# One chip, eight cross-attentions: plain fp32 projections, the stacks cleared by VectorE, and contiguous loads

## The chip, the cores and the metric

The kernel runs on the eight cores of one Trainium2 chip, each on its own: core b computes batch b, and no core waits for another. A core has TensorE (PE, with its weight loads listed as PEld), VectorE (DVE), ScalarE (ACT), GpSimd (POOL) and SyncE (SP, which here only issues DMAs). The metric is the device time of the slowest core, in microseconds (us).

## The reference

For each of 8 batches, x (512 x 256) attends to a context (512 x 256) with 16 heads of 16 dimensions, all in fp32:

```python
Q = (query @ Wq.T + bq).reshape(B, Sq, 16, 16).transpose(0, 2, 1, 3)
K = (key_value @ Wk.T + bk) ...      # the same shape
V = (key_value @ Wv.T + bv) ...
attn = softmax(einsum('bhqd,bhkd->bhqk', Q, K) / sqrt(16))
context = einsum('bhqk,bhkd->bhqd', attn, V) ...      # heads back side by side
y = context @ W_o.T + b_o + query
return (y - mean(y)) / sqrt(var(y) + 1e-5) * ln_gamma + ln_beta
```

## The kernel before

x and the context come transposed: 256 features as C = 2 halves of 128 partitions (`xT[:, 0]`, `xT[:, 1]`, `cT` alike), 512 rows each. The weights of Q and K come as four blocks of 128 output columns, named Q0, K0, K1, Q1; block 0 serves head groups 0 and 1, block 1 groups 2 and 3 (four heads a group).

Numbers are kept nearly at fp32 by splitting: a value is written as a high part in fp32r (TensorE's one-pass format) and a rest, also fp32r, and a product is the sum of three fp32r products: high by high, rest by high, high by rest. So each operand loaded gets a `high` (a cast) and a `rest` (a subtraction): VectorE makes the high parts of W_Q0, x half 0 and W_K1 and all rests, ScalarE the other high parts. `project(n)` then runs six products of 128 x 512 for each block, `project_v(t)` six of 128 x 256 for each of four V tiles.

A projected block is split again: ScalarE writes `high_part(n)` (with the bias), VectorE `rest_part(n)`. SP and GpSimd then copy these by DMA into the stacks `q_stack` and `k_stack`, three terms each, in which 16 dimensions of a head and its terms fill 64 partitions; one fp32r product of 64 x 512 then gives a score block. The unused quarter of the stacks must be zero, so GpSimd clears both stacks for each of the four groups at the start (eight memsets of 128 x 1024) and sets the ones beside V; each clear counts up `stacks_cleared`, for which `stack_group(g)` waits.

Then 32 score steps run: TensorE computes scores (`score(s)`), ScalarE their exponentials (`probs`), TensorE multiplies them with V and ones (`attend(n)`), VectorE divides, and after the last group comes the output product with W_o, the residual, the layer norm and three stores.

What sets the order: each engine runs a list written out by hand and waits on semaphores. VectorE's list begins with the clear of the warm-up operand, W_Q0's cast and rest, x half 0, the other rests, then the four `rest_part`. TensorE's begins with seven warm-up products (`keep_warm`), Q0, K0, K1, Q1, three V tiles, the first scores. SP's queue holds nine loads in the order W_Q0, x 0, x 1, W_K0, context 0, context 1, W_K1, W_Q1, W_V, then V's bias, then the copies of groups 0 and 1, constants, W_o, group 2, the residual, group 3. GpSimd loads the bias of Q and K, clears, then issues its share of the copies. ScalarE's first activation brings its table load with it.

Of the kernel before, what the change touches and what calls it, by code (L numbers as in the profile page):

```python
# [48 lines left out]
WARM_UP = 7  # L49
# [21 lines left out]
AS_THEY_COME = [(c, w, d) for c in range(C) for w, d in ((0, 0), (1, 0), (0, 1))]  # L71
RESTS_LAST = sorted(AS_THEY_COME, key=lambda product: product[1])
PROJECTION = {Q0: AS_THEY_COME, K0: AS_THEY_COME, K1: RESTS_LAST, Q1: RESTS_LAST}
# [4 lines left out]
def cross_attention(nc, x_t, ctx_t, x_rows, w_qk, w_v, w_o, qk_bias_in, v_bias_in, o_bias_in, gamma_in, beta_in,  # L78
                    consts_in, out):
    with ExitStack() as stack:  # L80
# [21 lines left out]
        qk_w_hi, qk_w_lo = sb("qk_w_hi", [P, 4, C, P], F32R), sb("qk_w_lo", [P, 4, C, P], F32R)  # L102
        v_w, v_w_hi, v_w_lo = sb("v_w", [P, C, D]), sb("v_w_hi", [P, C, D], F32R), sb("v_w_lo", [P, C, D], F32R)
        o_w, o_w_hi, o_w_lo = sb("o_w", [P, C, D]), sb("o_w_hi", [P, D], F32R), sb("o_w_lo", [P, D], F32R)
        cT, cT_hi, cT_lo = sb("cT", [P, C, S]), sb("cT_hi", [P, C, S], F32R), sb("cT_lo", [P, C, S], F32R)
        xT, xT_hi, xT_lo = sb("xT", [P, C, S]), sb("xT_hi", [P, C, S], F32R), sb("xT_lo", [P, C, S], F32R)
# [28 lines left out]
        minus_half = sb("minus_half", [P, 1])  # L135
        rstd = sb("rstd", [P, T])
# [18 lines left out]
        loaded, high_ready, rest_ready = [[sem(f"{n}_{what}") for n in operands] for what in ("loaded", "high", "rest")]  # L155
# [31 lines left out]

        def split(n):

            if n in (X0, X1):  # L190
                return [t[:, n - X0] for t in (xT, xT_hi, xT_lo)]
            if n in (CTX0, CTX1):
                return [t[:, n - CTX0] for t in (cT, cT_hi, cT_lo)]
            if n == W_V:
                return [t[:].rearrange("p c d -> p (c d)") for t in (v_w, v_w_hi, v_w_lo)]
            which = {W_Q0: Q0, W_K0: K0, W_K1: K1, W_Q1: Q1}[n]
            return [t[:, which].rearrange("p c d -> p (c d)") for t in (qk_w, qk_w_hi, qk_w_lo)]
# [31 lines left out]
        def _(sp):  # L229
# [21 lines left out]
            load(qk_w[:, Q0], w_qk[:, Q0], loaded[W_Q0])  # L251
            load(xT[:, 0], x_t[:, 0], loaded[X0])
            load(xT[:, 1], x_t[:, 1], loaded[X1])
            load(qk_w[:, K0], w_qk[:, K0], loaded[W_K0])
            load(cT[:, 0], ctx_t[:, 0], loaded[CTX0])
            load(cT[:, 1], ctx_t[:, 1], loaded[CTX1])
            load(qk_w[:, K1], w_qk[:, K1], loaded[W_K1])
            load(qk_w[:, Q1], w_qk[:, Q1], loaded[W_Q1])
# [29 lines left out]
        def _(pe):  # L288
            def products(bank, left, right):

                for c in range(C):
                    (l_hi, l_lo), (r_hi, r_lo) = left(c), right(c)
                    yield bank, l_hi, r_hi, c == 0, False
                    yield bank, l_lo, r_hi, False, False
                    yield bank, l_hi, r_lo, False, c == C - 1

            def project(n):

                weights, data = WEIGHTS[n], X0 if n in (Q0, Q1) else CTX0
                weight_parts, data_parts = (qk_w_hi, qk_w_lo), (xT_hi, xT_lo) if n in (Q0, Q1) else (cT_hi, cT_lo)  # L300
                for i, (c, w, d) in enumerate(PROJECTION[n]):

                    if n in (Q0, K0) and w == 0:
                        pe.wait_ge((high_ready, rest_ready)[d][data + c], 1)
                    if d == 0 and c == 0:
                        pe.wait_ge((high_ready, rest_ready)[w][weights], 1)
                    last = nc.tensor.matmul(qk_bank[n], weight_parts[w][:, n, c], data_parts[d][:, c], start=i == 0,  # L307
                                            stop=i == C * TERMS - 1)
                last.then_inc(projected, 1)

            def project_v(t):

                bank = pv[:, t // 2, t % 2 * D:(t % 2 + 1) * D]
                rows = slice(t * P, (t + 1) * P)
                if t == 0:
                    pe.wait_ge(high_ready[W_V], 1)
                    pe.wait_ge(rest_ready[W_V], 1)
                for bank, lhs, rhs, start, stop in products(
                        bank, lambda c: (cT_hi[:, c, rows], cT_lo[:, c, rows]),
                        lambda c: (v_w_hi[:, c], v_w_lo[:, c])):  # L320
                    last = nc.tensor.matmul(bank, lhs, rhs, start=start, stop=stop)  # L321
                if t % 2:
                    last.then_inc(v_projected, 1)
# [165 lines left out]
        def _(act):  # L489
            def high(n):  # L490
                whole, hi, _ = split(n)
                act.wait_ge(loaded[n], 16)
                nc.scalar.copy(hi, whole).then_inc(high_ready[n], 1)  # L493

# [46 lines left out]
        def _(dve):  # L541
            def high(n):
                whole, hi, _ = split(n)
                dve.wait_ge(loaded[n], 16)
                nc.vector.tensor_copy(hi, whole).then_inc(high_ready[n], 1)  # L545
# [315 lines left out]
```

## Time and profile before

| | us |
|---|---|
| median of 3 runs | 66.15 (66.01 to 66.37) |
| profiled execution, its own time | 66.45 |
| its span, first to last instruction (core 0, the slowest) | 64.7 |
| spans of the other cores | 63.5 to 64.5 |
| TensorE busy | 48.2 (74%) |
| VectorE busy | 40.5 (63%) |
| ScalarE busy | 38.1 (59%) |
| GpSimd busy | 17.9 (28%) |
| HBM read | 3.35 MB |

The span has three stages. Up to 23 us inputs are loaded, split, projected and stacked; from 23 to 53 us TensorE and ScalarE run the score steps; the rest is the output, the layer norm and the stores. An engine's busy time counts an instruction from its start to its end, whether it works or is held up inside. The profile gives the clock that was granted to TensorE as a share of 2.4 GHz: 1.00 is 2.4 GHz, 0.50 is 1.2 GHz.

### The profile page before, as it was taken

The page shows a single profiled execution, that of the slowest core. Times are in us where ns is not written, and L with a number is a line of the kernel's source. Part 1 is how long each engine was busy: PE and PEld are TensorE (multiplying, and loading weights), DVE is VectorE, ACT ScalarE, POOL GpSimd, SP SyncE. Part 2 cuts the span into 40 slices and gives each one's busy share as a digit, 9 for nine tenths or more (in the row PEclk, how much of TensorE's full clock was granted, in tenths as well). Part 3 has the DMA queues.
Part 4 walks back from the last instruction along what each step waited for, and adds up shares of the span by engine and source line. Part 5 has one row for each costly group of instructions (what it writes and reads, how often), then busy time and mean ns, then how long its engine had stood idle before and what let it go on. Part 6 is the DMA issues. An engine that isn't in the chain of part 4 may idle for free.

```text
span 64.7 us, 1172 instructions; the slowest of 8 cores (63.5 to 64.7 us)
## 1 busy us (share of the span) xinstructions
PE 48.2 (74%) x327; PEld 24.9 (39%) x327; DVE 40.5 (63%) x82; ACT 38.1 (59%) x51; POOL 17.9 (28%) x28
## 2 busy tenths in 40 slices
PE   0891000799999777999999999999999989990000
PEld 0320000677878654233333232223455447960000
DVE  2079999994286806930688998888453265697000
ACT  0000198004394049999999999999999980532000
POOL 1999994001254840000004900000000000354000
PEclk9999999999999999999999999999999999999955
DMA  0296996000568899788798540000000000005410
GB/s 0 81 103 216 267 367 262 3 0 0 129 146 224 237 245 275 156 272 196 130 319 245 97 69 0 0 0 0 10 0 0 0 0 10 0 10 165 153 32 10
DMA packets 4572, 7.16 MB, mean 111 GB/s; under 512 B 720, under 2 KB 2256, under 8 KB 4560
## 3 DMA queue, kind: packets, MB, share of 16 engines
q1 hardware_dynamic: 4144, 5.97, 36.0%
q0 software_dynamic: 416, 1.05, 5.5%
q8 instruction: 5, 0.08, 0.6%
q14 instruction: 7, 0.06, 0.5%
HBM read 3.35 MB, written 0.52 MB: 60 GB/s over the span
## 4 chain that ended last, share of the span: by engine, by line
PE 35%; issue 16%; ACT 15%; DVE 14%; DMA 9%; ACTq 1%; POOL 1%; DVEq 0%; POOLq 0%; SPq 0%
ACT probs L524 14%; DVE qk_w_hi L545 11%; PE scores L353 9%; PE pv L371 9%; PE scores L307 8%; DMA k_stack<-k_parts 6%; DMA qk_w<-w_qk 4%; PE scores L411 2%; PE scores L404 2%; DVE k_parts L555 1%; ACT k_parts L500 1%; PE pv L384 1%; POOL rstd L770 1%; PE pv L404 1%; DVE result L706 1%
## 5 line engine op out<-in xcount | busy, mean ns | idle before, releaser
L524 ACT ACTIVATE probs<-scores 128x1024 f32<-128x1024 f32 x32 | 29.4, 1200 | 2.8 <-PE scores L353 2.8
L353 PE MATMUL scores<-q_stack,k_stack 64*128 64x512 f32 (+1 forms) x80 | 14.2, 418 | 1.1 <-DMA k_stack<-k_parts 0.7
L371 PE MATMUL pv<-probs,v_ones 128*32 128x512 f32 x96 | 12.8, 605 | 0.0
L353 PEld LDWEIGHTS scores<-q_stack,k_stack 64*128 64x128 f32 x80 | 7.2, 184 | 13.9 <-issue 13.4
L545 DVE CAST qk_w_hi<-qk_w 128x256 fp32r<-128x256 f32 x2 | 7.3, 3653 | 1.8 <-DMA qk_w<-w_qk 1.8
L770 POOL TENSOR_TENSOR rstd<-var,minus_half 128x1 f32<-128x1 f32 x4 | 2.2, 556 | 19.9 <-ACT squares L506 19.9
L307 PE MATMUL scores<-xT_hi,qk_w_hi 128*128 128x512 f32 x4 | 2.2, 546 | 6.7 <-DVE xT_hi L545 6.7
L493 ACT ACT_TABLE_LOAD x1 | 1.3, 1283 | 7.9 <-DMA xT<-x_t 7.9
L598 DVE STREAM_TRANSPOSE turned<-pv 128x512 f32<-128x512 f32 (+1 forms) x5 | 3.0, 606 | 4.4 <-PE pv L384 3.0
L797 POOL TENSOR_TENSOR residual<-residual,o_bias 128x1024 f32<-128x1024 f32 x1 | 2.4, 2374 | 11.4 <-DMA residual<-x_rows 11.4
L425 PE MATMUL pv<-warm 128*128 128x512 bf16 x7 | 3.1, 627 | 1.9 <-DVE warm L714 1.9
L384 PE MATMUL pv<-probs,v_ones 128*32 128x256 f32 x64 | 4.3, 384 | 0.2 <-ACT probs L524 0.2
L609 DVE TENSOR_TENSOR context<-turned,recip 128x256 f32<-128x256 f32 (+1 forms) x5 | 4.0, 799 | 0.5
L782 POOL DMA_DIRECT2D q_stack<-q_parts x4 | 2.1, 534 | 6.8 <-ACT q_parts L500 6.8
L307 PEld LDWEIGHTS scores<-xT_hi,qk_w_hi 128*128 128x128 f32 x4 | 1.0, 248 | 7.8 <-issue 7.7
L789 POOL MEMSET q_stack<- 128x1024 f32 x4 | 3.9, 970 | 0.0
L790 POOL MEMSET k_stack<- 128x1024 f32 x4 | 3.9, 970 | 0.0
L500 ACT ACTIVATE q_parts<-scores,qk_bias 128x512 fp32r<-128x512 f32 x2 | 1.4, 689 | 4.2 <-PE scores L307 4.2
L371 PEld LDWEIGHTS pv<-probs,v_ones 128*32 128x32 f32 x96 | 1.9, 108 | 2.7 <-issue 2.5
L563 DVE TENSOR_TENSOR v_ones<-pv,v_bias 128x512 f32<-128x512 f32 x2 | 1.4, 692 | 2.4 <-PE pv L321 2.3
L782 POOL DMA_DIRECT2D k_stack<-k_parts x4 | 2.1, 528 | 2.0 <-ACT k_parts L500 2.0
L500 ACT ACTIVATE k_parts<-scores,qk_bias 128x512 fp32r<-128x512 f32 x2 | 1.4, 689 | 1.9 <-PE scores L307 1.9
(91 smaller groups left out, 77.7 us busy)
## 6 DMA issues: line engine op xcount, KB each, us to landing
q_stack<-q_parts SPq DMA_DIRECT2D x8, 128.0 KB, 3.5
k_stack<-k_parts SPq DMA_DIRECT2D x8, 128.0 KB, 3.3
qk_w<-w_qk SPq DMA_DIRECT2D x4, 128.0 KB, 6.1
xT<-x_t SPq DMA_DIRECT2D x2, 256.0 KB, 5.7
cT<-ctx_t SPq DMA_DIRECT2D x2, 256.0 KB, 6.4
q_stack<-q_parts POOLq DMA_DIRECT2D x4, 128.0 KB, 3.6
k_stack<-k_parts POOLq DMA_DIRECT2D x4, 128.0 KB, 4.1
residual<-x_rows SPq DMA_DIRECT2D x1, 512.0 KB, 5.6
```

The lines of the kernel that those rows point to most:

```text
L307: last = nc.tensor.matmul(qk_bank[n], weight_parts[w][:, n, c], data_parts[d][:, c], start=i == 0, stop=i == C * TERMS - 1)
L353: last = nc.tensor.matmul(scores[:, s % RING, bank, col:col + q1 - q0], k_stack[rows_of(head), head // 2, kt * P:(kt + 1) * P], q_stack[ro ...
L371: last = nc.tensor.matmul(pv[LANES * j:LANES * (j + 1), g % 2, :], v_ones[:, kt, GROUP * g + j, :], probs[:, n % PROBS, j, :], start=kt == ...
L384: last = nc.tensor.matmul(context_bank(g, q0, q1)[LANES * j:LANES * (j + 1)], v_ones[:, kt, GROUP * g + j, :], probs[:, n % PROBS, 2 * par ...
L425: nc.tensor.matmul(pv[:, 0, :], warm[:, 0:P], warm[:], start=True, stop=True)
L500: nc.scalar.activation(hi, qk_bank[n], ACT.Identity, bias=bias).then_inc(part_high, 1)
L524: nc.scalar.activation(probs[:, n % PROBS, 2 * part:2 * part + 2, :], scores[:, s % RING], ACT.Exp, scale=SCORE_SCALE).then_inc(probs_read ...
L545: nc.vector.tensor_copy(hi, whole).then_inc(high_ready[n], 1)
L609: nc.vector.tensor_tensor(context[:, b0:b1, r:r + DK], turned[:, b0:b1, 0:DK], recip[:, b0:b1].unsqueeze(2).to_broadcast([P, b1 - b0, DK]) ...
L782: pool.dma_start(*term(g, t, of_q)).then_inc(done[g], 16)
L789: nc.gpsimd.memset(q_stack[:, pairs].bitcast(F32), 0.0).then_inc(stacks_cleared, 1)
L790: nc.gpsimd.memset(k_stack[:, pairs].bitcast(F32), 0.0).then_inc(stacks_cleared, 1)
```

## The change

TensorE now multiplies the loaded fp32 operands as they are (`project`, `project_v`): two plain fp32 products for a block instead of six in fp32r, two for a V tile. All `high` and `rest` of loaded operands are gone, and with them their tiles and semaphores. `high_part`, `rest_part` and the stacks stay as they are. VectorE clears the stacks instead of GpSimd, right behind its first memset and ahead of the four `rest_part`; GpSimd keeps the ones. ScalarE begins with an exponential of one column, which brings the table load. Twelve warm-ups run instead of seven. The host lays out W_q/W_k, x and context so that each load reads one block of consecutive bytes of DRAM; the destinations and the bytes of each load stay the same.

```diff
-WARM_UP = 7
+WARM_UP = 12
...
-            load(qk_w[:, Q0], w_qk[:, Q0], loaded[W_Q0])
-            load(xT[:, 0], x_t[:, 0], loaded[X0])
+            load(qk_w[:, Q0], w_qk[Q0], loaded[W_Q0])
+            load(xT[:, 0], x_t[0], loaded[X0])
...
-                weights, data = WEIGHTS[n], X0 if n in (Q0, Q1) else CTX0
-                weight_parts, data_parts = (qk_w_hi, qk_w_lo), (xT_hi, xT_lo) if n in (Q0, Q1) else (cT_hi, cT_lo)
-                for i, (c, w, d) in enumerate(PROJECTION[n]):
...
-                    last = nc.tensor.matmul(qk_bank[n], weight_parts[w][:, n, c], data_parts[d][:, c], start=i == 0,
-                                            stop=i == C * TERMS - 1)
+                data, landed = (xT, X0) if n in (Q0, Q1) else (cT, CTX0)
+                pe.wait_ge(loaded[WEIGHTS[n]], 16)
                 for c in range(C):
+                    if n in (Q0, K0):
+                        pe.wait_ge(loaded[landed + c], 16)
+                    last = nc.tensor.matmul(qk_bank[n], qk_w[:, n, c], data[:, c], start=c == 0, stop=c == C - 1)
...
+                    pe.wait_ge(loaded[W_V], 16)
+                for c in range(C):
+                    last = nc.tensor.matmul(bank, cT[:, c, t * P:(t + 1) * P], v_w[:, c], start=c == 0, stop=c == C - 1)
...
-            for n in (X1, W_K0, CTX0, CTX1):
-                high(n)
+
+            act.wait_ge(power_ready, 1)
+            nc.scalar.activation(first_exp[:], minus_half[:], ACT.Exp)
             high_part(Q0)
             high_part(K0)
-            high(W_Q1)
-            high(W_V)
...
             nc.vector.memset(warm[:], 0.0).then_inc(warm_ready, 1)
-            for n in (W_Q0, X0):
-                high(n)
-                rest(n)
...
+            for g in range(GROUPS):
+                pairs = slice(g * SLOTS, (g + 1) * SLOTS)
+                for stacks in (q_stack, k_stack):
+                    nc.vector.memset(stacks[:, pairs].bitcast(F32), 0.0).then_inc(stacks_cleared, 1)
             rest_part(Q0)
...
-            for g in range(GROUPS):
-                pairs = slice(g * SLOTS, (g + 1) * SLOTS)
-                nc.gpsimd.memset(q_stack[:, pairs].bitcast(F32), 0.0).then_inc(stacks_cleared, 1)
-                nc.gpsimd.memset(k_stack[:, pairs].bitcast(F32), 0.0).then_inc(stacks_cleared, 1)
-                if g == 0:
-                    nc.gpsimd.memset(v_ones[:, :, :, DK:2 * DK], 1.0).then_inc(ones_ready, 1)
+            nc.gpsimd.memset(v_ones[:, :, :, DK:2 * DK], 1.0).then_inc(ones_ready, 1)
...
-    w_qk = np.stack([rows_in(part.T) for part in (q_w[0], k_w[0], k_w[1], q_w[1])], axis=1)
+    w_qk = np.stack([rows_in(part.T) for part in (q_w[0], k_w[0], k_w[1], q_w[1])], axis=0)
```

The start of VectorE's list before, up to the rest of the first Q block (`q_parts`); `warm` is the warm-ups' operand, `_hi` and `_lo` are high parts and rests of loaded operands:

```order
L714 MEMSET warm 128x512
L545 CAST qk_w_hi<-qk_w 128x256 [waits w_q0_loaded]
L550 TENSOR_TENSOR qk_w_lo<-qk_w,qk_w_hi 128x256 [waits w_q0_high]
L545 CAST xT_hi<-xT 128x512 [waits x0_loaded]
L550 TENSOR_TENSOR xT_lo<-xT,xT_hi 128x512 [waits x0_high]
L550 TENSOR_TENSOR xT_lo<-xT,xT_hi 128x512 [waits x1_high]
L550 TENSOR_TENSOR qk_w_lo<-qk_w,qk_w_hi 128x256 [waits w_k0_high]
L550 TENSOR_TENSOR cT_lo<-cT,cT_hi 128x512 [waits ctx0_high]
L550 TENSOR_TENSOR cT_lo<-cT,cT_hi 128x512 [waits ctx1_high]
L545 CAST qk_w_hi<-qk_w 128x256 [waits w_k1_loaded]
L555 SCALAR_TENSOR_TENSOR q_parts<-scores,qk_bias,q_parts 128x512 [waits part_high]
```

The same start of VectorE's list in the changed kernel, up to the rests of the projected blocks:

```order
L667 MEMSET warm 128x512
L672 MEMSET q_stack 128x1024
L672 MEMSET k_stack 128x1024
L672 MEMSET q_stack 128x1024
L672 MEMSET k_stack 128x1024
L672 MEMSET q_stack 128x1024
L672 MEMSET k_stack 128x1024
L672 MEMSET q_stack 128x1024
L672 MEMSET k_stack 128x1024
L508 SCALAR_TENSOR_TENSOR q_parts<-scores,qk_bias,q_parts 128x512 [waits part_high]
L508 SCALAR_TENSOR_TENSOR k_parts<-scores,qk_bias,k_parts 128x512 [waits part_high] x2
```

Nine instructions that wait for loads or casts left the list ahead of `q_parts`; eight clears, which wait for nothing, came in.

TensorE's list before, behind the warm-ups, from the first product of Q0 to the last of K0 (`_high` and `_rest` in a wait name the splits of a loaded operand):

```order
L307 MATMUL scores<-xT_hi,qk_w_hi 128x512 [waits x0_high,w_q0_high]
L307 MATMUL scores<-xT_hi,qk_w_lo 128x512 [waits w_q0_rest]
L307 MATMUL scores<-xT_lo,qk_w_hi 128x512 [waits x0_rest]
L307 MATMUL scores<-xT_hi,qk_w_hi 128x512 [waits x1_high]
L307 MATMUL scores<-xT_hi,qk_w_lo 128x512
L307 MATMUL scores<-xT_lo,qk_w_hi 128x512 [waits x1_rest]
L307 MATMUL scores<-cT_hi,qk_w_hi 128x512 [waits ctx0_high,w_k0_high]
L307 MATMUL scores<-cT_hi,qk_w_lo 128x512 [waits w_k0_rest]
L307 MATMUL scores<-cT_lo,qk_w_hi 128x512 [waits ctx0_rest]
L307 MATMUL scores<-cT_hi,qk_w_hi 128x512 [waits ctx1_high]
L307 MATMUL scores<-cT_hi,qk_w_lo 128x512
L307 MATMUL scores<-cT_lo,qk_w_hi 128x512 [waits ctx1_rest]
```

TensorE's list in the changed kernel, from the warm-ups to the first scores (`scores<-q_stack,k_stack`):

```order
L394 MATMUL pv<-warm 128x512 x11
L281 MATMUL scores<-xT,qk_w 128x512 [waits w_q0_loaded,x0_loaded]
L281 MATMUL scores<-xT,qk_w 128x512 [waits x1_loaded]
L281 MATMUL scores<-cT,qk_w 128x512 [waits w_k0_loaded,ctx0_loaded]
L281 MATMUL scores<-cT,qk_w 128x512 [waits ctx1_loaded]
L281 MATMUL scores<-cT,qk_w 128x512 [waits w_k1_loaded]
L281 MATMUL scores<-cT,qk_w 128x512
L281 MATMUL scores<-xT,qk_w 128x512 [waits w_q1_loaded]
L281 MATMUL scores<-xT,qk_w 128x512
L290 MATMUL pv<-v_w,cT 128x256 [waits w_v_loaded]
L290 MATMUL pv<-v_w,cT 128x256 x5
L322 MATMUL scores<-q_stack,k_stack 128x512 [waits k_stacked_0,k_stacked_pool_0,q_stacked_0,q_stacked_pool_0]
```

The waits for splits are waits for loads now, and a block has two products instead of six.

## Rows read from the trace of the kernel before

**Rows 1.** Chain of waits, core 0: start us, length us, what.

```profile
1.07 2.40 DMA qk_w<-w_qk
...
3.56 7.03 DVE qk_w_hi L545
...
11.70 5.47 PE scores L307 x12
...
17.26 0.70 ACT k_parts L500
...
18.05 0.76 DVE k_parts L555
...
18.88 3.68 DMA k_stack<-k_parts
22.55 0.46 issue
23.01 0.51 PE scores L353 x2
...
24.53 1.03 ACT probs L524
...
55.63 0.43 PE scores L411 x2
```

**Rows 2.** Timeline, core 0: start, length, engine, line, operation, out<-in, count, idle before.

```profile
1.24 0.48 DVE L714 MEMSET warm<- 128x512 bf16 x1 [1.24 <-PEq L811]
...
1.87 3.15 PE L425 MATMUL pv<-warm 128*128 128x512 bf16 x7 [1.87 <-DVE warm L714]
...
3.56 7.02 DVE L545 CAST qk_w_hi<-qk_w 128x256 fp32r<-128x256 f32 x1 [1.83 <-DMA qk_w<-w_qk]
...
7.89 1.28 ACT L493 ACT_TABLE_LOAD   x1 [7.89 <-DMA xT<-x_t]
...
9.46 0.97 POOL L790 MEMSET k_stack<- 128x1024 f32 x1
...
14.30 0.28 DVE L545 CAST qk_w_hi<-qk_w 128x256 fp32r<-128x256 f32 x1
...
17.54 0.39 PE L307 MATMUL scores<-cT_hi,qk_w_hi 128*128 128x512 f32 x1
...
17.77 0.40 PE L307 MATMUL scores<-cT_lo,qk_w_hi 128*128 128x512 f32 x1
```

**Rows 3.** Stretches, core 7: length, PE, PEld, DVE, ACT, POOL, PEclk, DMA share, GB/s.

```profile
5.00:11.00 6.00, 0.03 (x1) 0.00 (x0) 5.90 (x2) 2.92 (x4) 5.44 (x7) 0.78 0.86 209
11.00:15.00 4.00, 3.29 (x8) 2.60 (x9) 3.49 (x8) 0.91 (x2) 0.00 (x0) 0.50 0.15 56
```

**Rows 4.** Tile cT, core 0: issues (duration ns, first and last start us), landings.

```profile
L231 SPq DMA_DIRECT2D cT<-ctx_t x2: 432/432/432, 2.9 to 3.4; - x2
...
DMA to landing us min/median/max: 6.3/6.4/6.5
```

**Rows 5.** Tile cT, core 6: landings.

```profile
DMA to landing us min/median/max: 7.8/7.9/8.0
```

**Rows 6.** Spans and mean granted clock of cores.

```profile
core 0: 64.7 us, clock 0.976
...
core 6: 64.5 us, clock 0.971
```

**Rows 7.** Timeline of TensorE, core 6: the first scores.

```profile
22.66 0.73 PE L353 MATMUL scores<-q_stack,k_stack 64*128 64x512 f32 x4 [0.72 <-DMA k_stack<-k_parts]
```

**Rows 8.** Stretches, core 0, columns as in rows 3.

```profile
3.46:5.20 1.74, 1.56 (x4) 0.30 (x2) 1.64 (x1) 0.00 (x0) 1.74 (x3) 1.00 1.05 90
8.60:9.90 1.30, 0.00 (x0) 0.00 (x0) 1.30 (x1) 1.29 (x3) 1.30 (x3) 1.00 1.09 401
```

**Rows 9.** Timeline of TensorE, core 7: the first short product.

```profile
15.26 0.39 PE L307 MATMUL scores<-cT_lo,qk_w_hi 128*128 128x512 f32 x1
```

**Rows 10.** DMA issues: out<-in, engine, operation, count, KB, us to landing.

```profile
qk_bias<-qk_bias_in POOLq DMA_DIRECT2D x1, 2.0 KB, 5.6
```

More of the change, by code:

```diff
@@ L154, in cross_attention @@
         operands = ("w_q0", "x0", "x1", "w_k0", "ctx0", "ctx1", "w_k1", "w_q1", "w_v")
-        loaded, high_ready, rest_ready = [[sem(f"{n}_{what}") for n in operands] for what in ("loaded", "high", "rest")]
+        loaded = [sem(f"{n}_loaded") for n in operands]
         o_w_loaded = sem("o_w_loaded")
@@ L186, in cross_attention @@
         out_rows = out.rearrange("(t p) d -> p t d", p=P)
[L188 to L197, printed above, removed]
         def parts_of(n):
@@ L248, in stack_group @@
                     sp.dma_start(*term(g, t, False)).then_inc(k_stacked[g], 16)
-            load(qk_w[:, Q0], w_qk[:, Q0], loaded[W_Q0])
-            load(xT[:, 0], x_t[:, 0], loaded[X0])
[L253 to L258, printed above, removed]
+            load(qk_w[:, Q0], w_qk[Q0], loaded[W_Q0])
+            load(xT[:, 0], x_t[0], loaded[X0])
+            load(xT[:, 1], x_t[1], loaded[X1])
+            load(qk_w[:, K0], w_qk[K0], loaded[W_K0])
+            load(cT[:, 0], ctx_t[0], loaded[CTX0])
+            load(cT[:, 1], ctx_t[1], loaded[CTX1])
+            load(qk_w[:, K1], w_qk[K1], loaded[W_K1])
+            load(qk_w[:, Q1], w_qk[Q1], loaded[W_Q1])
             load(v_w[:], w_v, loaded[W_V])
@@ L288, in _, with project @@
         def _(pe):
-            def products(bank, left, right):
+            def project(n):
+                data, landed = (xT, X0) if n in (Q0, Q1) else (cT, CTX0)
+                pe.wait_ge(loaded[WEIGHTS[n]], 16)
                 for c in range(C):
[L292 to L297, printed above, removed]
-                weights, data = WEIGHTS[n], X0 if n in (Q0, Q1) else CTX0
-                weight_parts, data_parts = (qk_w_hi, qk_w_lo), (xT_hi, xT_lo) if n in (Q0, Q1) else (cT_hi, cT_lo)
-                for i, (c, w, d) in enumerate(PROJECTION[n]):
[L303 to L306, printed above, removed]
-                    last = nc.tensor.matmul(qk_bank[n], weight_parts[w][:, n, c], data_parts[d][:, c], start=i == 0,
-                                            stop=i == C * TERMS - 1)
+                    if n in (Q0, K0):
+                        pe.wait_ge(loaded[landed + c], 16)
+                    last = nc.tensor.matmul(qk_bank[n], qk_w[:, n, c], data[:, c], start=c == 0, stop=c == C - 1)
                 last.then_inc(projected, 1)
@@ L313, in project_v @@
                 bank = pv[:, t // 2, t % 2 * D:(t % 2 + 1) * D]
-                rows = slice(t * P, (t + 1) * P)
                 if t == 0:
[L316 to L321, printed above, removed]
+                    pe.wait_ge(loaded[W_V], 16)
+                for c in range(C):
+                    last = nc.tensor.matmul(bank, cT[:, c, t * P:(t + 1) * P], v_w[:, c], start=c == 0, stop=c == C - 1)
                 if t % 2:
@@ L489, in _ @@
         def _(act):
[L490 to L493, printed above, removed]
             def high_part(n):
@@ L541, in _ @@
         def _(dve):
[L542 to L545, printed above, removed]
-            def rest(n):
-                whole, hi, lo = split(n)
-                dve.wait_ge(high_ready[n], 1)
-                nc.vector.tensor_tensor(lo, whole, hi.bitcast(F32), ALU.subtract).then_inc(rest_ready[n], 1)
             def rest_part(n):
@@ L714, in _ @@
             nc.vector.memset(warm[:], 0.0).then_inc(warm_ready, 1)
-            for n in (W_Q0, X0):
-                high(n)
-                rest(n)
-            for n in (X1, W_K0, CTX0, CTX1):
-                rest(n)
-            high(W_K1)
+            for g in range(GROUPS):
+                pairs = slice(g * SLOTS, (g + 1) * SLOTS)
+                for stacks in (q_stack, k_stack):
+                    nc.vector.memset(stacks[:, pairs].bitcast(F32), 0.0).then_inc(stacks_cleared, 1)
             rest_part(Q0)
-            rest(W_K1)
             rest_part(K0)
-            rest(W_Q1)
-            rest(W_V)
             rest_part(K1)
```

17 lines of the change are left out of this document (7 added, 10 removed).

## The prediction

> **What bounds the kernel now.** I read the chain of waits first, since it tells which work sets the end. After 11.70 us it runs projections, K's two parts, the copy of K's parts to the stacks and the scores [rows 1]. Before 11.70 us stands one instruction: VectorE's cast of the first weight block, 3.56 to 10.59. Then comes the timeline, to see why it is so long: the same cast of the same shape takes 0.28 us at 14.30, and while it took 7.02 us GpSimd ran its eight clears and the ones, one behind the other, the last from 9.46 to 10.43 [rows 2]. The cast ends 0.16 us after that clear. So the cast is not work but a wait for GpSimd, some 6.7 us long, whenever the inputs land. It is no matter of core 0: on core 7 VectorE counts 5.90 and GpSimd 5.44 of the 6 us from 5 to 11 as busy [rows 3]. Third, the landings, because they are what is late next: core 0's last context half is issued at 3.4 and takes up to 6.5 us, so it lands at 9.9 [rows 4]; on core 6, the latest, it takes 8.0 us and lands at 11.4 [rows 5]. Today both are hidden. Last, the spans and the first scores of core 6: it starts scores at 22.66 and ends at 64.5, core 0 at 23.01 and 64.7 [rows 1, 6, 7].
>
> **The change, part by part.**
>
> Splits and clears. Gone are the casts and rests of weights, x and context on ScalarE and VectorE, and with them the 7 us wait. TensorE now waits for loads alone.
>
> Plain fp32 products. The split product of 512 columns costs one pass: the starts of two neighbours at 17.54 and 17.77 lie 0.23 us apart [rows 2]. A plain fp32 product stands in the output stage: 256 columns take 0.43 us and appear as two records [rows 1], so 512 columns take 0.85 us, at the higher clock level; at the lower one, where seven warm-ups of one pass and 512 columns take 3.15 us [rows 2], or 0.43 us each, four passes cost 1.71 us. A projection is thus 2 x 0.85 = 1.71 us instead of 6 x 0.23 = 1.40 us, and a V tile 2 x 0.43 = 0.85 us instead of 6 x 0.12 = 0.70 us. Alone this part loses 4 x 0.31 + 3 x 0.15 = 1.7 us ahead of the scores. The fourth V tile lies behind the first scores, while ScalarE works on its first exponentials until 25.56 [rows 1]; its 0.15 us I put at nothing, at 0.15 us if that cover goes.
>
> The new path on one core. The last product of K0 waits for the last context half. From its landing: 0.10 us for the wait, 0.85 us of product, and 0.30 us until ScalarE starts (drain and semaphore: the last of the twelve ends at 17.17 in the chain and ScalarE starts at 17.26, and the tail of a record overlaps the next by some 0.2 us). From ScalarE's start to the first scores the chain takes 23.01 - 17.26 = 5.75 us [rows 1]: high part, rest, 3.68 us of copying, issue. Sum: landing + 7.0 us. TensorE's own queue needs as much from the same landing: 0.85 for K0, 1.71 for K1, 1.71 for Q1, 3 x 0.85 for V, 6.8 us with 0.2 us of waits. The two tie, so each tenth lost on either side shows.
> Core 0: 9.9 + 7.0 = 16.9 against 23.01, a gain of 6.1 us, span 58.6. Core 6: 11.4 + 7.0 = 18.4 against 22.66, a gain of 4.3 us, span 60.2. The stages behind the scores keep their lengths, since their instructions and loads are the same and shift together. The slowest core counts: 60.2.
>
> Clears on VectorE. Its clear of 512 bf16 elements takes 0.48 us, GpSimd's of 1024 fp32 0.97 us [rows 2]. If an instruction costs the same for any size it is 0.48 us, if by element 0.97 us; four casts of 256 elements at 0.28 us make an upper end of 1.12 us. I take 0.97, which both nearest rows give: eight last 7.8 us from 1.72, until 9.5. The first two, which group 0's copies need, are there by 3.7. Queued behind them is Q0's rest, wanted at about 9.8 on core 0. At 1.12 us they end at 10.7, and K0's rest, wanted at 11.9, still finds VectorE free. So the clears cost nothing, by the cover of the loads.
>
> The early table. ScalarE loads its table at 7.89, for 1.28 us [rows 2], off the chain. Now it stands at about 1.2 us, ahead of any input. Left out, it would fall on Q0's high part, at 9.1, and end 0.1 us before K0's is due. Nothing gained or lost; 0.3 us at most if Q0 comes late.
>
> Contiguous loads. The bytes, the queue and the order stay. While the first blocks move, core 0 gets 90 GB/s with its DMA engines busy all through; from 8.60 it gets 401 GB/s [rows 8], and both stretches read rows at a pitch of 4 KB. So the pitch is not what makes the first stretch slow, and I take no gain. [...] Bounds from rows: the first load lands 2.40 us after its issue [rows 1], so the last half could be there at 5.8; or all come 1 us later than core 6's.
>
> Twelve warm-ups. They last from 1.87 to 7.0 at 0.43 us, and end before core 0's second x half lands at 7.9 [rows 2]; they delay nothing. What they give is the clock. On core 0 the products from 11.70 are 0.43 us apart for some 5.5 us, and 0.23 us apart by 17.5, the higher level [rows 2]. On core 7 that comes at 15.3, after 3.5 us of products, and its row reads 0.50 from 11 to 15 after 0.78 from 5 to 11 [rows 3, 9]: the clock had fallen there, so seven warm-ups had raised it, too late to be of use. (Core 0's rows read 1.00 throughout; where no change has yet been recorded, I go by the spacing.) Counted from 1.87, 3.5 to 5.6 us of products end at 5.4 to 7.5, so with twelve most cores reach the higher level before or at Q0. I take the higher level from K0's last product on.
>
> **The sum.** The profiled execution took 66.45 us, 1.75 us around its span of 64.7. New: 60.2 + 1.75 = 61.95. Its time stands 0.30 us above the median of 66.15; on the median's footing, 61.65. I say 61.6.
>
> **The rivals.**
>
> Clock still low. A core whose clock rises late pays 0.85 us more for each plain product. If only K0's last product is caught, core 6 loses 0.9 us; if K1 is caught too, 2.6 us in TensorE's queue: 62.5 to 64.2, about 63.3. For it: the moment differs by 2 us between cores, and eight of them must be lucky. Against: the core with the latest loads has had most time.
>
> Early loads. If contiguous blocks cure the first stretch and all lands by 5.8, TensorE begins with the last warm-up at 7.0, K0 ends at 10.4, and scores start at 10.4 + 6.0 = 16.4 on every core: core 6 gains 6.2 us, span 58.3, time 59.7. For it: the slow rate of [rows 8] comes just where eight cores start together. Against: that the later loads at the same pitch ran at 401 GB/s.
>
> The wait changes sides. GpSimd held up VectorE; VectorE's clears may hold up GpSimd, whose first job is the bias of Q and K. If that is issued only at 9.5, it lands 5.6 us later [rows 10], at 15.1; Q0's and K0's high parts follow at 15.1 and 15.8, and scores at 15.8 + 5.75 = 21.6: a gain of 1.1 to 1.4 us, about 64.9. The same comes of clears of 1.8 us each. The Trainium skill (SBUF — State Buffer, Who interferes with whom) says that a VectorE instruction with at most one SBUF input and outside its two-port modes does not contend with GpSimd, which speaks against it; no run here has shown long clears on VectorE.
>
> Slower: the lower clock all the way. Plain products have eight passes where the splits have six, so they lose most if the clock does not rise. On core 6 from 11.4: K0's last 1.71, K1 and Q1 6.83, V 5.12, scores at 25.1, 2.4 us later than now: 68.5. It is slower than today if the clock rises after 20.3 (from there on half of what is left just reaches 22.66), 8.9 us into unbroken products. The rows show 5.6 us at most, so this needs gaps between products, at the waits for the loads, to put the rise off.
>
> **Chances.** Forecast 0.56 (60.9 to 62.5), clock still low 0.20, early loads 0.14, the wait changes sides 0.06, slower 0.04. The range takes in early loads to 59.5 and the late clock to 64.2. A measurement here tells about 0.5% (0.33 us) from no change: faster 0.95, since only the last case and a small part of the one before fail it; same 0.01; slower 0.04.
>
> **What would show it.** VectorE: eight clears of about 0.97 us from 1.7, no 7 us instruction. TensorE: projections of four records 0.43 us apart, the first behind x's landing, K0's last behind the last context half; scores within 0.1 us of both the end of V and the landing of K's copy. Core 0's and core 6's scores, 0.35 us apart today, start as far apart as their landings. ScalarE: a table load near 1.2. The forecast is wrong if scores start before 16 or after 20 on the slowest core, if a context half lands by 8 us everywhere, if products are 0.85 us apart behind 12 us, or if the stretch from first scores to the end of a core is not within 0.5 us of today's 41.7.

## The result, and the profile after

| | before | after |
|---|---|---|
| median, us | 66.26 (66.01 to 66.66, 4 runs) | 61.23 (60.82 to 63.05, 4 runs) |
| profiled execution, us | 66.45 | 60.82 |
| its span, us | 64.7 (core 0) | 59.0 (core 4) |
| first scores, mean of the eight cores | 22.67 | 17.02 |
| first scores to last exponential's end | 30.02 to 30.05 | 30.03 to 30.05 |
| last exponential's end to the end of the core | 10.6 to 11.8 | 10.6 to 11.6 |

The ratio is 0.917, with a 95% interval of 0.908 to 0.925. In some runs of the changed kernel and its variants adjacent cores were granted some 0.83 of the clock throughout the score steps; ratios leave these runs out (the 63.05 us in the table is one), and e5_after and e6_no_table, which have no run or one run free of it, are read by their traces.

The table says where the time went: the score steps last as long as before to 0.03 us, the tail is within its old spread, and the first scores come 5.65 us earlier. The profiled execution became 5.63 us shorter. So all of it lies ahead of the first scores.

The first lines of the profile of after, and its row of granted clock in 40 slices:

```profile
span 59.0 us, 1107 instructions; the slowest of 8 cores (57.5 to 59.0 us)
...
PE 49.8 (84%) x316; PEld 22.7 (38%) x316; DVE 34.8 (59%) x78; ACT 35.6 (60%) x46; POOL 10.8 (18%) x20
...
PEclk9999999999999999999999999999999999999855
```

TensorE is busy for 1.6 us more than before, in a span that is 5.7 us shorter. The clock row reads 9 until its work ends; by the spacing of the records this core's warm-ups still ran at the lower level (0.43 us each), and everything behind Q0's first record at the higher one.

The chain of waits of after, core 0 (start, length, what). It answers to [rows 1]:

```profile
1.98 5.59 DMA xT<-x_t
7.57 0.14 issue
7.71 2.83 PE scores L281 x6
...
10.62 0.70 ACT k_parts L464
...
11.41 0.76 DVE k_parts L508
...
12.23 4.34 DMA k_stack<-k_parts
...
17.03 0.51 PE scores L322 x2
```

VectorE's cast, 7.03 us of the chain before, is gone; a landing stands in its place. It is not the landing that I had named: it is the second half of x, issued at 1.98 and there at 7.57. Behind it TensorE does six records (a record is one line of the trace; a plain product of 512 columns has two) without a pause, and K's parts follow as before. Only core 3's chain starts at the last context half. On cores 1, 2, 5 and 7 it starts at x too, and on cores 4 and 6 at no load. The chain of core 4, the slowest:

```profile
1.88 5.28 PE pv L394 x12
7.16 7.26 PE scores L281 x16
14.42 2.59 PE pv L290 x12
17.01 0.36 issue
17.37 0.51 PE scores L322 x2
```

Here TensorE never waits from 1.88 to 17.01: the twelve warm-ups, the projections and three V tiles stand one behind the other. The second x half had landed at 6.8, before the warm-ups ended at 7.16.

The timeline of core 0 of after, VectorE, ScalarE and GpSimd up to the first rests (start, length, engine, line, what, idle before). It answers to [rows 2]:

```profile
1.89 0.91 DVE L672 MEMSET q_stack<- 128x1024 f32 x1 [0.16 <-issue]
2.96 0.91 DVE L672 MEMSET k_stack<- 128x1024 f32 x1 [0.16 <-issue]
...
9.41 0.91 DVE L672 MEMSET k_stack<- 128x1024 f32 x1 [0.16 <-issue]
10.23 0.63 DVE L508 SCALAR_TENSOR_TENSOR q_parts<-scores,qk_bias,q_parts 128x512 fp32r<-128x512 f32 x1
11.41 0.75 DVE L508 SCALAR_TENSOR_TENSOR k_parts<-scores,qk_bias,k_parts 128x512 fp32r<-128x512 f32 x1 [0.54 <-ACT k_parts L464]
...
1.24 1.28 ACT L475 ACT_TABLE_LOAD   x1 [1.24 <-POOL minus_half L733]
...
8.90 0.69 ACT L464 ACTIVATE q_parts<-scores,qk_bias 128x512 fp32r<-128x512 f32 x1 [6.17 <-PE scores L281]
...
1.62 0.71 POOL L734 DMA_DIRECT2D qk_bias<-qk_bias_in  x1 [0.46 <-issue]
```

A clear starts every 1.07 us though its row says 0.91. Q0's high part is written from 8.90 to 9.59, and its rest starts at 10.23, 0.6 us late, behind the last clear. K0's rest starts on time. The table load is over at 2.5. GpSimd issues the bias of Q and K at 1.62, beside VectorE's clears.

The landings of the context halves, core 6 of after, against [rows 5]:

```profile
DMA to landing us min/median/max: 5.3/5.4/5.5
```

That is 2.5 us earlier than before on this core. Over the eight cores the later half took 5.2 to 6.7 us, 5.85 on average, against 5.9 to 8.0 and 6.9 before. The first stretch did not become faster with it. Core 0 of after, against [rows 8] (length, PE, PEld, DVE, ACT, POOL, clock, DMA share, GB/s):

```profile
3.46:5.20 1.74, 1.74 (x5) 0.59 (x4) 1.42 (x3) 0.00 (x0) 0.00 (x0) 1.00 0.96 79
```

Core 7, in the stretches of [rows 3], whose clock read 0.78 and 0.50:

```profile
5.00:11.00 6.00, 5.58 (x15) 2.13 (x13) 5.11 (x6) 0.80 (x2) 0.55 (x1) 1.00 0.96 264
11.00:15.00 4.00, 4.00 (x13) 2.16 (x12) 1.50 (x2) 1.94 (x3) 1.57 (x3) 1.00 0.85 210
```

### The profile page after: what moved, and what is told of

The parts are those of the page before. It is cut to its first block, busy times and chain, and to the rows that moved or that the text cites. A ratio compares the mean times of both kernels' runs of the same rounds, so it can differ in the third digit from the quotient of the medians.

```text
span 59.0 us, 1107 instructions; the slowest of 8 cores (57.5 to 59.0 us)
## 1 busy us (share of the span) xinstructions
PE 49.8 (84%) x316; PEld 22.7 (38%) x316; DVE 34.8 (59%) x78; ACT 35.6 (60%) x46; POOL 10.8 (18%) x20
## 4 chain that ended last, share of the span: by engine, by line
PE 61%; issue 14%; ACT 12%; DVE 2%; POOL 1%; ACTq 1%; POOLq 0%; DVEq 0%
PE pv L340 13%; PE scores L322 13%; PE scores L281 12%; ACT probs L487 12%; PE pv L394 9%; PE pv L290 4%; PE scores L380 2%; PE scores L373 2%; PE pv L353 1%; POOL rstd L719 1%; PE pv L373 1%; DVE warm L667 1%; DVE result L659 1%; PE pv L380 1%; ACTq L492 1%
## 5 line engine op out<-in xcount | busy, mean ns | idle before, releaser
L394 PE MATMUL pv<-warm 128*128 128x512 bf16 x12 | 5.3, 627 | 1.9 <-DVE warm L667 1.9
L281 PE MATMUL scores<-xT,qk_w 128*128 128x512 f32 x8 | 4.2, 649 | 0.0
L672 DVE MEMSET q_stack<- 128x1024 f32 x4 | 3.6, 912 | 0.6 <-issue 0.6
L672 DVE MEMSET k_stack<- 128x1024 f32 x4 | 3.6, 912 | 0.6 <-issue 0.6
L290 PE MATMUL pv<-v_w,cT 128*128 128x256 f32 x16 | 3.9, 386 | 0.0
L281 PE MATMUL scores<-cT,qk_w 128*128 128x512 f32 x8 | 3.6, 592 | 0.0
L290 PEld LDWEIGHTS pv<-v_w,cT 128*128 128x128 f32 x16 | 3.0, 190 | 1.2 <-issue 0.8
L394 PEld LDWEIGHTS pv<-warm 128*128 128x128 bf16 x12 | 1.6, 140 | 4.6 <-issue 4.6
L562 DVE TENSOR_TENSOR context<-turned,recip 128x256 f32<-128x256 f32 (+1 forms) x5 | 3.0, 609 | 0.5
L508 DVE SCALAR_TENSOR_TENSOR k_parts<-scores,qk_bias,k_parts 128x512 fp32r<-128x512 f32 x2 | 1.5, 752 | 1.9 <-ACT k_parts L464 1.9
```

Of the source, the lines that this page charges most:

```text
L281: last = nc.tensor.matmul(qk_bank[n], qk_w[:, n, c], data[:, c], start=c == 0, stop=c == C - 1)
L290: last = nc.tensor.matmul(bank, cT[:, c, t * P:(t + 1) * P], v_w[:, c], start=c == 0, stop=c == C - 1)
L394: nc.tensor.matmul(pv[:, 0, :], warm[:, 0:P], warm[:], start=True, stop=True)
L562: nc.vector.tensor_tensor(context[:, b0:b1, r:r + DK], turned[:, b0:b1, 0:DK], recip[:, b0:b1].unsqueeze(2).to_broadcast([P, b1 - b0, DK]) ...
L672: nc.vector.memset(stacks[:, pairs].bitcast(F32), 0.0).then_inc(stacks_cleared, 1)
```

## The experiments

My theory: the gain is VectorE's wait behind GpSimd's clears; the warm-ups secure the clock; table and clears cost nothing; and, from the traces above, the layout is worth something after all. The rivals are named with each. Runs of one set share a chip and its runs of the kernel before: e1 to e4, e5 to e8, e9 to e12.

### The cast that waits, alone (e4_act_casts)

```diff
-            for n in (X1, W_K0, CTX0, CTX1):     # ScalarE's list
+            for n in (W_Q0, X0, X1, W_K0, CTX0, CTX1):
                 high(n)
...
-            for n in (W_Q0, X0):                 # VectorE's list
-                high(n)
-                rest(n)
-            for n in (X1, W_K0, CTX0, CTX1):
+            for n in (W_Q0, X0, X1, W_K0, CTX0, CTX1):
                 rest(n)
```

> The kernel before with one edit: ScalarE instead of VectorE casts W_Q0 and x half 0; clears, splits, loads and seven warm-ups stay. Theory (the 7 us were VectorE's cast waiting for GpSimd's clears): VectorE's subtractions run at 0.42 and 0.69 us beside the clears, the first projection starts when x lands (7 to 8) instead of 11.7, K0 ends some 2.5 us behind the last context half (9.3 to 11.4), and 2 to 4 us are gained: 62 to 64 us. Rival (the wait is of every VectorE instruction that reads SBUF, or the splits' own chain is as long): less than 0.7 us gained, 65.5 us or more.

Measured: 62.83 us, the median of all seven runs, which spread from 61.72 to 63.38, beside 66.52 for the kernel before. Two casts on another engine bring 3.7 us by the medians, with the splits, GpSimd's clears, the late table and the older layout all in place. First scores come at 18.90 on average instead of 22.67. The chain of this kernel, core 0:

```profile
1.52 5.69 DMA xT<-x_t
7.28 0.63 ACT xT_hi L493
8.16 5.13 PE scores L307 x12
```

The chain begins with a load here too: without a cast in VectorE's list nothing else in the kernel needed the 7 us. That it was GpSimd that the cast waited for is in the trace of before. The cast starts on each core when its weights land, and the eight cores range from 3.56 to 4.45; it ends on all of them between 10.58 and 10.59, some 0.15 us behind GpSimd's last clear. The latest start is core 2's:

```profile
4.45 6.14 DVE L545 CAST qk_w_hi<-qk_w 128x256 fp32r<-128x256 f32 x1 [2.72 <-DMA qk_w<-w_qk]
```

A run with the cast left on VectorE and the clears alone moved away was not made.

### The clears back on GpSimd (e3_pool_clears)

```diff
-                for stacks in (q_stack, k_stack):            # VectorE
-                    nc.vector.memset(stacks[:, pairs].bitcast(F32), 0.0).then_inc(stacks_cleared, 1)
...
+                nc.gpsimd.memset(q_stack[:, pairs].bitcast(F32), 0.0).then_inc(stacks_cleared, 1)
+                nc.gpsimd.memset(k_stack[:, pairs].bitcast(F32), 0.0).then_inc(stacks_cleared, 1)
```

> The changed kernel with the clears back on GpSimd. Theory (the old wait was a two-port cast of VectorE behind GpSimd's clears, and with no cast of a loaded operand left there is nothing to hold up): time within 0.3 us of 61.2; GpSimd ends its clears at 10.4, just ahead of its first copy. Rival (the clears cost by their place: VectorE's rests write while GpSimd clears, or the first copies wait for GpSimd): 0.5 to 1.5 us slower, 61.7 to 62.7.

Measured: 61.60 us, ratio 0.926 (0.921 to 0.932), first scores at 17.54 on average. By the ratios (0.911 and 0.917 for the changed kernel in other sets) that is 0.6 to 1.0 us above it, but not a price of the clears alone: on this chip the granted clock fell around the first scores. Core 2 of this kernel, from 17 to 30 (columns as above):

```profile
17.00:30.00 13.00, 13.00 (x76) 5.15 (x78) 6.45 (x17) 10.86 (x12) 1.76 (x4) 0.81 0.82 239
```

Three V tiles ahead of the scores take 3.15 us on this core instead of 2.59, and that alone is 0.56 us; the score steps last 0.2 to 0.4 us longer on every core. So little is left for the place of the clears, whose price stays open: 61.60 lies between the theory's range and the rival's. Of the 7 us wait nothing comes back when the clears return to GpSimd.

### The clock: seven and ten warm-ups (e1_seven, e8_ten)

```diff
-WARM_UP = 12
+WARM_UP = 7
```

> The changed kernel with seven warm-ups instead of twelve. Theory (the warm-ups give the clock): the seven end at 5.0 us on every core; on some cores the lower level then reaches into Q0 and K0, each plain product caught costs 0.85 us more, and the slowest of eight cores is 0.9 to 2.6 us later: 62.1 to 63.8 us. Rival (the warm-ups only stand in the way: on the slowest core they end at 7.16 and its x half lies landed since 6.8): 0.3 us faster, 60.9 us, with products 0.43 us apart for Q0 on the slow cores but nothing lost behind the context's landing.

Measured: 62.54 us, in the theory's range, ratio 0.940 (0.934 to 0.945), 0.94 us above e3 on the same chip, which has the clears on GpSimd besides. On cores 4 and 7 all four records of Q0 ran at the lower level, on core 3 some of Q0's and of K's. TensorE on core 4, and then on core 6, which was spared:

```profile
5.78 3.75 PE L281 MATMUL scores<-xT,qk_w 128*128 128x512 f32 x4 [0.76 <-DMA xT<-x_t]
...
5.77 1.96 PE L281 MATMUL scores<-xT,qk_w 128*128 128x512 f32 x4 [0.75 <-DMA xT<-x_t]
```

The same four records start within 0.01 us of each other and take 3.75 or 1.96 us. The scores of these three cores then start at 18.4 to 19.2. So the warm-ups pay on the slowest cores and not on average: on spared cores seven let Q0 start earlier, and the mean first scores are as in e3 (17.57 and 17.54). The latest scores of the two traces, 19.24 and 18.70, account for about half of the 0.94 us.

```diff
-WARM_UP = 12
+WARM_UP = 10
```

> The changed kernel with ten warm-ups, which end at 6.2 us at the lower level. Theory (warm-ups give the clock, and seven cost 1.2 us): ten leave some core at the lower level for part of the projections, 0.2 to 0.8 us slower than twelve. Rival (on the cores that never rise during the warm-ups the last ones only delay Q0, by 0.9 us at most): 0.2 to 0.5 us faster.

Measured: ratio 0.914 (0.909 to 0.919), not told apart from twelve, so neither the theory nor the rival shows. Ten end by 6.3 at the latest instead of 7.16, so Q0 starts earlier, but on some cores it begins at the lower level. Core 2 of this kernel:

```profile
6.09 2.73 PE L281 MATMUL scores<-xT,qk_w 128*128 128x512 f32 x4
```

What two warm-ups fewer gain at the start, Q0's 2.73 instead of 1.88 us gives back.

### The layout (e2_strided, e9_after, e10_strided)

```diff
-            load(qk_w[:, Q0], w_qk[Q0], loaded[W_Q0])
-            load(xT[:, 0], x_t[0], loaded[X0])
+            load(qk_w[:, Q0], w_qk[:, Q0], loaded[W_Q0])
+            load(xT[:, 0], x_t[:, 0], loaded[X0])
...
```

> The changed kernel with the loads and the layout of before: rows of 1 or 2 KB at a pitch of 4 KB. Theory (the layout brings the loads forward): the last context half lands again 5.9 to 8.0 us after its issue instead of 5.2 to 6.7, at 9.3 to 11.4, and on the latest core scores start 7.0 us behind it, near 18.4 instead of 17.5: 62.1 us. Rival (the landings differ for other reasons, such as the moment or the traffic of the other engines): landings stay at 5.2 to 6.7 and the time within 0.3 us of 61.2.

Measured: 62.06 us, ratio 0.932 (0.927 to 0.937), 0.46 us above e3 beside it; the later context half took 6.66 us on average, first scores came at 17.9. As e3 differs from it in the clears too, I ran the pair again, with the changed kernel itself beside it:

> The changed kernel as it is, beside its variants on one chip: the yardstick for the two with the older layout and with ten clears. If nothing depends on the chip, 61.2 us and 0.917 of the kernel before, undisturbed spans of 57 to 59.1 us, context halves landing at 5.2 to 6.7 us behind their issue, first scores at 16.5 to 17.5.

> The changed kernel with the older layout of W_q/W_k, x and context in DRAM, a second time, now beside the changed kernel itself. Theory: contiguous blocks land earlier; context halves at 6.0 to 7.3 us instead of 5.2 to 6.7 behind their issue, first scores of the slowest core about 0.7 later, time 0.4 to 0.9 us above the changed kernel's. Rival: the layout does nothing and the earlier landings come from the chip or from what other queues move: time within 0.3 us of the changed kernel's, landings the same.

Measured: 60.92 us with contiguous blocks, ratio 0.911 (0.903 to 0.919); 61.64 with the older layout, ratio 0.925 (0.919 to 0.930). The later context half lands after 6.1 and 6.6 us on average, first scores come at 17.03 and 17.52. Over all traces taken the means fall into two groups: 5.8 to 6.1 us where the blocks are contiguous (after, e1, e3, e5 to e9, e11), 6.4 to 6.9 in the five others (before, e2, e4, e10, e12). The chain of a core whose context is late, with contiguous blocks (core 1 of e9):

```profile
2.92 6.90 DMA cT<-ctx_t
9.96 5.39 PE scores L281 x12
```

And with the older layout (core 7 of e10):

```profile
2.92 7.26 DMA cT<-ctx_t
10.31 5.39 PE scores L281 x12
```

From this landing to the first scores both take 8.04 us. So the layout acts through the landings. The latest scores of these two traces lie 0.36 us apart and the means 0.49, so the landings account for half to two thirds of the 0.7 us of time. The intervals of the two ratios just touch, but two pairs on two chips go the same way and the mean landings of the two groups do not overlap: the rival, that the layout does nothing, falls.

### The early table (e6_no_table, e5_after)

> The changed kernel once more, as the yardstick of the three beside it on the same chip. Expected from its first runs: 60.8 to 61.5 us, 0.91 to 0.925 of the kernel before. If it comes out at 0.93 like the version with the old layout, the layout gains nothing.

Measured: 63.05 us. Of this run only the trace is used: first scores at 17.2 on average, like after's. The edit of the other:

```diff
-            act.wait_ge(power_ready, 1)
-            nc.scalar.activation(first_exp[:], minus_half[:], ACT.Exp)
```

> The changed kernel without the early exponential on ScalarE, so that its table load falls on Q0's high part. The sum of the prediction: the load starts near 9.1 and ends 1.28 us later, Q0's high part ends about when K0's is due, K0's start moves by 0 to 0.3 us: 0 to 0.3 us slower than the changed kernel. Rival (the table load comes before the wait for Q0 and hides behind the loads by itself, or Q0's late parts hold up the copies of group 0): 0.0, or 0.8 us and more slower.

Measured: 63.33 us (times are not compared here, for the reason given with the result) and first scores at 18.22 on average, 1.0 us later than e5's on the same chip. The price of the cover was badly sized, and the second half of the rival held. ScalarE on core 4, and then SP's issues there:

```profile
9.66 1.28 ACT L464 ACT_TABLE_LOAD   x1 [9.66 <-PE scores L281]
10.96 0.69 ACT L464 ACTIVATE q_parts<-scores,qk_bias 128x512 fp32r<-128x512 f32 x1
11.58 0.69 ACT L464 ACTIVATE k_parts<-scores,qk_bias 128x512 fp32r<-128x512 f32 x1
...
11.72 1.40 SPq L227 DMA_DIRECT2D q_stack<-q_parts  x2
13.22 2.08 SPq L233 DMA_DIRECT2D k_stack<-k_parts  x2
```

I had looked at ScalarE alone: the load ends just ahead of K0's high part, so nothing seemed lost. But Q0's part is now only 0.62 us ahead of K0's, VectorE's rests and SP's copies of Q stand right before K's, and K's copies are issued late. In after, core 4's K copies are issued as follows:

```profile
11.85 1.38 SPq L233 DMA_DIRECT2D k_stack<-k_parts  x2
```

1.37 us earlier, and core 4's scores at 17.37 instead of 19.31. Of the 1.37 us, 0.5 lie in K0's high part itself, which starts at 11.09 in after.

### How much cover the clears have (e11_ten_clears)

```diff
+            for half in range(2):
+                nc.vector.memset(spare[:, half], 0.0)
             for g in range(GROUPS):
```

> The changed kernel with two more clears of 128 x 1024 on VectorE, of a tile that nothing uses, ahead of the eight. It measures the cover of the clears. Theory (a clear takes 1.07 us from start to start, and the eight are hidden until K0's rest is wanted at 11.4 to 11.9): ten end at 12.4, Q0's rest starts there, K0's rest at 13.1, 1.2 to 1.7 us later than now; scores as much later, or up to 0.5 more since Q0's copies and K0's share a queue; time 62.4 to 63.2. Rival (TensorE's own queue or the copies set the scores whatever VectorE does): time within 0.4 us of the changed kernel's.

Measured: 61.86 us, ratio 0.928 (0.923 to 0.934), 0.94 us above e9 beside it; first scores at 17.90 on average, 0.87 later. VectorE on core 4:

```profile
11.55 0.91 DVE L675 MEMSET k_stack<- 128x1024 f32 x1 [0.16 <-ACT k_parts L465]
12.38 0.63 DVE L509 SCALAR_TENSOR_TENSOR q_parts<-scores,qk_bias,q_parts 128x512 fp32r<-128x512 f32 x1
12.93 1.40 DVE L509 SCALAR_TENSOR_TENSOR k_parts<-scores,qk_bias,k_parts 128x512 fp32r<-128x512 f32 x2
```

K0's high part is written from 10.81 to 11.50 on this core; its rest starts at 12.93, 1.4 us late. On average 0.87 us of such delays reach the scores, less than forecast: on five of e9's cores it was V, not K's copy, that came last, so the copies had some time to spare. Ten clears are not free. Nor are eight everywhere, as core 0 of e9 shows, where K0's high part starts as early as 9.94. Its chain to the first scores runs through all eight clears:

```profile
9.41 0.91 DVE k_stack L672
10.33 0.56 DVE q_parts L508
...
12.21 3.99 DMA k_stack<-k_parts
```

Q0's high part was there at 8.91, but its rest waits for the last clear, and SP issues K's copies only behind the copy of that rest. TensorE had ended V and waited 0.79 us. The scores of that core start at 16.65, 1.2 us ahead of the slowest core's, so the time does not show it.

### The split products with clock and casts mended (e12_casts_twelve)

```diff
-WARM_UP = 7
+WARM_UP = 12
```

on top of e4's edit.

> The kernel before with two edits: the casts of W_Q0 and x half 0 on ScalarE instead of VectorE, and twelve warm-ups instead of seven. Splits, GpSimd's clears and the older layout stay. Theory (the change's gain is the cast that waited for GpSimd plus the clock; plain fp32 products as such give nothing): K0's high part 0.7 to 1.3 us earlier than with the casts alone, at about 12.0, first scores at 17.5 to 18.2, time 61.2 to 62.0, most of the way to the changed kernel's. Rival (the plain products give what is left, since no cast or rest stands between a landing and its product): 62.5 to 63, no better than the casts alone.

Measured: 62.76 us, ratio 0.940 (0.934 to 0.946); first scores at 18.90 on average, as with the casts alone. My theory fell, and the time lies in the rival's range: what this kernel lacks of the change is worth something of its own. The chain of this kernel, core 1:

```profile
1.52 5.82 DMA xT<-x_t
7.42 0.63 ACT xT_hi L493
8.29 3.63 PE scores L307 x12
```

From the landing at 7.34 to the first product 0.95 us pass, for the cast, its wait and the issue; in after it is 0.14. The early table is no part of the difference: with the casts on ScalarE the table load starts at 3.3 to 4.6 on the eight cores, ahead of the second x half. And the clock is lost again on core 0 (columns as above):

```profile
2.00:8.00 6.00, 6.00 (x15) 2.01 (x13) 1.12 (x2) 2.21 (x3) 6.00 (x8) 1.00 0.84 138
8.00:10.00 2.00, 0.19 (x1) 0.00 (x0) 0.00 (x0) 0.64 (x2) 2.00 (x3) 1.00 0.90 319
10.00:14.00 4.00, 3.88 (x9) 2.83 (x10) 3.60 (x7) 2.21 (x4) 1.00 (x2) 0.57 0.52 169
```

TensorE does next to nothing from 8 to 10, waiting for the second x half and its cast, and from 10 to 14 the clock reads 0.57: mostly the lower level.

### One V tile less ahead of the scores (e7_two_v)

```diff
-V_FIRST = 3
+V_FIRST = 2
```

> The changed kernel with two V tiles ahead of the first scores instead of three (the other two behind the second score step). Theory (TensorE's queue and the copy of K's parts tie): V ends 0.86 us earlier, and the scores only gain what TensorE had been late, 0 to 0.3 us, since the copy lands 5.9 to 6.4 us behind K0's high part: 0 to 0.3 us faster. Rival (TensorE's queue is the bound alone): 0.8 us faster. Second rival (the two late tiles hold up the third score step and V's bias): 0.3 us or more slower.

Measured: ratio 0.926 (0.921 to 0.932), no faster than the changed kernel. TensorE on core 2 then waits for the other leg of the tie:

```profile
17.18 0.73 PE L322 MATMUL scores<-q_stack,k_stack 64*128 64x512 f32 x4 [1.65 <-DMA k_stack<-k_parts]
17.85 1.99 PE L290 MATMUL pv<-v_w,cT 128*128 128x256 f32 x8
```

The V tile was the work that filled this wait. First scores come at 17.06 on average, no earlier than the changed kernel's. The second rival held: the two late tiles stand ahead of the third score step, ScalarE waits 0.65 us for it, and from the first scores to the last exponential's end it takes 30.8 us on every core instead of 30.0. No variant is shown to beat the changed kernel.

### The sum of it

Three kernels of the last set make a ladder on one chip, in mean first scores (the first from the trace of before) and time: 22.67 and 66.79 before; 18.90 and 62.76 with the casts moved and twelve warm-ups; 17.52 and 61.64 with plain products, early table and the clears on VectorE; 17.03 and 60.92 with the layout. So 3.8 us of the 5.6 at the scores are the wait that ended, 1.4 came with the plain products, 0.5 are the layout. Of the 1.4 some 0.8 us are the way from landing to product, as on core 1 above; how the clock, the landings (6.9 and 6.6 us) and the place of the clears share the rest is not shown.

## Why the prediction came out as it did, step by step

It said 61.6, and 61.23 was measured. The sum itself gave a span of 60.2 and 61.95 us for the profiled execution, which came out at 59.0 and 60.82, so the sum was 1.1 us too long, and the agreement of the medians is in part luck. Some steps held, and the misses partly cancelled.

**The cast is a wait.** Held: e4, and the common end on all eight cores. GpSimd has no such wait now: its bias is issued at 1.62 and lands after 4.6 us, so the wait did not change sides. The Trainium skill (SBUF — State Buffer, Who interferes with whom) says that a VectorE instruction with at most one SBUF input, outside the two-port modes, does not contend with GpSimd; the trace agrees, as GpSimd's issue beside the clears takes 0.71 us and the ones 0.97, as in the kernel before.

**Plain products.** Size held: records 0.43 us apart, three V tiles in 2.59 us where I had 2.55. What I called a loss "alone" of 1.7 us is, with what came along, a gain of 1.4 at the scores in the last set: the loss counted TensorE's passes, and the path also contains the cast, the rest and their waits.

**The path.** "The last product of K0 waits for the last context half", landing plus 7.0. This step failed on seven of the eight cores. On core 0 that half landed at 3.4 + 5.7 = 9.1, and the step would give 16.1; scores came at 17.03. The halves of x and context now land so close that TensorE's list is the constraint: it begins at the second x half, at the warm-ups, or in e9 at the first context half. Core 3 of after is the exception: its last context half lands at 9.33, and scores come 7.2 us behind it. Where context is late (core 1 of e9, last half at 10.5, scores at 17.86) it is the landing plus 7.4.

**The tie.** I had scores within 0.1 us of both legs. The legs lie up to 0.5 us apart: on core 0 V ends at 16.54 and K's copy releases the scores at 17.03; on cores 1, 3 and 5 V is last. From K0's high part to the scores I took 5.75 us; they take 5.85 to 6.41. On core 0 the copy alone takes 4.34 us where the sum had 3.68. The tie is real all the same: taking V out (e7) or delaying K (e11) shows the other leg at once.

**The landings.** "I take no gain" from contiguous blocks failed: 0.5 us at the mean first scores, 0.7 in time. I argued from [rows 8] that a later stretch with the same pitch reached 401 GB/s; that row is of one core, and core 0 was not the latest. The rival of early loads did not come either: only the first blocks of a core land before 5 us, and the first stretch still moves 79 GB/s. With eight cores loading at once the older layout, with its pitch of 4 KB, cost 0.5 us of landing (6.1 and 6.6 us in e9 and e10). The Trainium skill (DMA: Bandwidth & Descriptors, Latency and other measured facts) lists a loss of bandwidth for far larger row pitches: 207 GB/s at 512 KiB and 103 at 8 MiB, where 214 is full. No run here has such pitches.

Path and landings cancel in part: for core 6 I had landing 11.4 and scores 18.4; they were 8.9 and 17.27. The forecast comes near the kernel with the older layout (e10): I had span 60.2 and 61.6 us, and it has 59.7 and 61.64. There too two misses cancel: its latest scores come 7.3 us behind a landing at 10.9, and I had 7.0 behind 11.4.

**The clears.** 0.97 us each, until 9.5: they take 1.07 from start to start, until 10.3. That they "cost nothing" held for the time, since K0's rest is wanted at 11.4. I had passed over Q0's rest: on core 0 it is 0.6 us late, and on core 0 of e9 the clears hold up the scores by it.

**The early table.** "0.3 us at most" if left out failed: 1.0 at the scores, through Q0's copies in K0's way. The forecast time does not hang on it, as the change has the early load.

**Twelve warm-ups.** That they "delay nothing" failed on cores 4 and 6, where they end at 7.16, Q0 could have begun at 4.7 and 5.7, and the whole chain hangs on them. What that costs in time the runs don't tell: ten took as long. That they bring the higher level at or before Q0 held, but for one record: on these two cores Q0's four records take 2.3 us instead of 1.88, and all behind them is 0.43 us apart.

**The end.** "First scores to the end within 0.5 us of 41.7" missed on cores 0 and 2, with 40.7, and by a hair on core 6, with 41.1. The yardstick was wrong: I had it from two cores, and core 5 before had 40.65 already.

## What to carry to other kernels

An instruction that lasts 25 times as long as its twin is a wait; look for what ends just ahead of it on another engine, and move one of the two before rewriting anything: here this alone gave two thirds of the gain. When a long wait goes, follow every engine's list from each landing anew, the last load is not by itself what releases the work, and a helper's price includes what queues behind it, as Q's copies did behind the table load. A conversion between a landing and the first product costs its waits as well as its time, so here more passes on TensorE were the shorter way.

## What the runs showed of the hardware that was not expected

The row of a VectorE clear of 1024 fp32 elements says 0.91 us, while eight of them start every 1.07 us; 1.07 is what a sum must use. The Trainium skill (VectorE: DVE Perf Modes, Zero memsets can be issued as uint32) states one cycle per element whatever the type. One size does not test that, and the spacing is not in proportion: from the start of VectorE's clear of 512 elements to the next clear it is 0.65 us (1.24 to 1.89), more than half of 1.07.

The granted clock has more states than the two that the kernel before shows. In e3 it reads 0.81 to 0.84 from 17 to 30 on cores 0 to 3, between the two levels, and 1.00 again from 30 to 45; on core 2 eight products with V take 1.19 us there instead of 0.99. The kernels before and after differ in that TensorE's work is almost unbroken from 1.9 us on in the latter; that this is the cause is not shown, since the changed kernel itself ran without it in all four runs of e9 and in all but one of its first runs.
